# A graph layer on one core: the second product's bias is copied into PSUM by ScalarE, and the product moves behind the selection products

### Which function is being tuned?

```python
w = silu(rbf @ We1 + be1) @ We2 + be2          # per edge, 64 -> 128 -> 128
m = w * (h[src] @ Wlin)                        # per edge, gathered by source node
agg = segment_sum(m, dst, num_segments=6250)   # edges come sorted by dst
out = silu(agg @ Wn1 + bn1) @ Wn2 + bn2        # per node
x = layernorm(x + (h + out))                   # h is x
```

### Which lines change?

One bias product ahead of the loop makes the bias rows in a PSUM bank, and ScalarE keeps them in `bias_rows` in SBUF. In every step but the last two, once VectorE has read a `w_ps` bank, ScalarE copies the kept rows into that bank (`seed`), ahead of its copy of the parts. From the third supertile on the second product has no bias product and adds to what ScalarE wrote. In TensorE's step the second product of the next supertile now stands behind the sum of the parts and the selection products, directly ahead of `window_parts`.

```diff
+        bias_rows = sb("bias_rows", [P, TILES * H], F32)
...
+            act.wait_ge(bias_made, 1)
+            act.activation(bias_rows[:, :], h1_ps[0][:, :], ACT.Copy).then_inc(bias_kept, 1)
+
+            def seed(n, place):
+
+                act.wait_ge(msg_ready, n + 1)
+                act.wait_ge(bias_kept, 1)
+                act.activation(w_ps[place][:, :], bias_rows[:, :], ACT.Copy).then_inc(w_seeded, 1)
...
                     act.activation(pick_sb[:, :], pick_ps[:, 0:PICK_COLS], ACT.Copy).then_inc(pick_copied, 1)
+                if to_come(it, j) > 2:
+                    seed(n, j % 2)
                 act.wait_ge(part_ready, n + 1)
...
+            pe.matmul(h1_ps[0][:, :], ones3[:, :], split_rows[:, 0, :], start=True, stop=True).then_inc(bias_made, 1)
...
-                if not at_first(it, j, 2):
+                if at_first(it, j, 2):
+                    pe.wait_ge(bias_kept, 1)
+                else:
                     pe.wait_ge(silu_done, nth(it, j))
...
             def second_product(it, j):
                 pe.wait_ge(silu_done, nth(it, j) + 1)
-                if not at_first(it, j, 2):
-                    pe.wait_ge(msg_ready, nth(it, j) - 1)
-                with_bias(w_ps[j % 2], 0, [h1_sb[:, j % 2, t * P:(t + 1) * P] for t in range(TILES)],
-                          We2_sb[:, :], w_ready)
+                if at_first(it, j, 2):
+                    with_bias(w_ps[j % 2], 0, [h1_sb[:, j % 2, t * P:(t + 1) * P] for t in range(TILES)],
+                              We2_sb[:, :], w_ready)
+                    return
+                pe.wait_ge(w_seeded, nth(it, j) - 1)
+                for t in range(TILES):
+                    last = pe.matmul(w_ps[j % 2][:, t * H:(t + 1) * H], h1_sb[:, j % 2, t * P:(t + 1) * P],
+                                     We2_sb[:, :], start=False, stop=(t == TILES - 1), skip_group_check=True)
+                last.then_inc(w_ready, 1)
...
-                if left_over > 1:
-                    second_product(it, j + 1)
                 if raw(it, j + 1):
                     raw_turn(j + 1)
                 if not at_first(it, j, 1):
                     window_sum(nth(it, j) - 1, 1 - j % 2)
                 if units_at(it, j):
                     pick_units(*units_at(it, j))
+                if left_over > 1:
+                    second_product(it, j + 1)
                 window_parts(it, j)
```

More of the change, by code:

```diff
@@ L178, in build_gnn_layer @@
         raw_ready = sem("raw_ready")
+        bias_made = sem("bias_made")
+        bias_kept = sem("bias_kept")
+        w_seeded = sem("w_seeded")
         pick0_stored = sem("pick0_stored")
```

### Where does the old version spend its time?

One profiled execution on the slowest core, in us unless ns is written; L12 is line 12 of the kernel. 1 busy time (PEld: TensorE's weight loads), 2 busy tenths in 40 slices (PEclk: granted clock), 3 DMA queues, 4 the chain that ended last, 5 costly groups with the idle time before them and its releaser, 6 DMA issues.

```text
span 1888.6 us, 38817 instructions
## 1 busy us (share of the span) xinstructions
PE 1746.0 (92%) x11915; PEld 1256.1 (67%) x12117; DVE 1407.6 (75%) x2238; ACT 451.5 (24%) x954; POOL 1411.1 (75%) x1488
## 2 busy tenths in 40 slices
PE   7879999999999989999999999989999999999896
PEld 6656767676666667676666666656767666666674
DVE  6777777777777687877777777777777777777773
ACT  4112222222122222222222222223222222222323
POOL 7767777777777777777777777777777777777775
PEclk9889999999999999999999999999999999999998
DMA  7923332332332332333232323323332332333331
GB/s 256 145 69 98 97 97 86 98 98 81 91 96 88 98 108 82 97 92 98 87 98 85 98 82 91 98 86 109 99 96 82 92 96 86 98 92 92 95 93 47
DMA packets 95906, 183.15 MB, mean 97 GB/s; under 512 B 46054, under 2 KB 47340, under 8 KB 95724
## 3 DMA queue, kind: packets, MB, share of 16 engines
q0 software_dynamic: 47360, 97.09, 18.8%
q1 hardware_dynamic: 41904, 81.77, 13.1%
q10 hardware_dynamic: 6588, 3.61, 1.3%
HBM read 175.93 MB, written 6.49 MB: 97 GB/s over the span
## 4 chain that ended last, share of the span: by engine, by line
PE 89%; issue 5%; ACT 2%; DVE 2%; DMA 0%; ACTq 0%; DVEq 0%
PE pick_ps L704 22%; PE w_ps L633 21%; PE pick_ps L706 20%; PE h_ps L644 11%; PE part_ps L662 7%; PE w_ps L631 3%; PE agg_ps L672 3%; PE pick_ps L715 1%; ACT pick_sb L559 1%; PE h_ps L759 1%; DVE stats L950 1%; ACT hl_y L588 0%; DMA bias<-in_bn 0%; DVE hl_y L945 0%; ACT hl_hi L518 0%
## 5 line engine op out<-in xcount | busy, mean ns | idle before, releaser
L458 POOL DMA_INDIRECT hl_src<-hl_table,idx_sb x1464 | 1386.9, 947 | 455.8 <-issue 436.7
L898 DVE TENSOR_TENSOR hot_ring<-src_bc,const_ps 128x1024 fp32r<-128x1024 int32 (+1 forms) x825 | 950.4, 1196 | 2.4 <-issue 0.3
L704 PE MATMUL pick_ps<-hot_ring,hl_hi 128*128 128x512 f32 x1617 | 673.2, 416 | 0.2 <-DVE hot_ring L898 0.2
L706 PE MATMUL pick_ps<-hot_ring,hl_lo 128*128 128x512 f32 x1617 | 636.0, 393 | 0.0
L633 PE MATMUL w_ps<-We_sb,h_sb 128*128 128x128 f32 x3224 | 429.9, 277 | 32.1 <-issue 27.8
L633 PEld LDWEIGHTS w_ps<-We_sb,h_sb 128*128 128x128 f32 x3224 | 432.6, 195 | 11.2
L916 DVE TENSOR_TENSOR msg_sb<-w_ps,hl_src 128x512 f32<-128x512 f32 x403 | 276.2, 685 | 209.0 <-DMA hl_src<-hl_table,idx_sb 173.0
L563 ACT ACTIVATE part_sb<-part_ps 128x128 f32<-128x128 f32 x403 | 111.4, 277 | 1088.0 <-PE part_ps L662 1072.7
L704 PEld LDWEIGHTS pick_ps<-hot_ring,hl_hi 128*128 128x128 f32 x1617 | 306.2, 189 | 60.8 <-DVE hot_ring L898 9.4
L706 PEld LDWEIGHTS pick_ps<-hot_ring,hl_lo 128*128 128x128 f32 x1617 | 305.7, 189 | 52.4
L530 ACT ACTIVATE h_sb<-h_ps,be_sb 128x512 f32<-128x512 f32 x403 | 275.8, 685 | 163.8 <-PE h_ps L644 163.8
(11 more groups left out here) (82 smaller groups left out, 299.3 us busy)
## 6 DMA issues: line engine op xcount, KB each, us to landing
rbf_sb<-in_rbfT SPq DMA_DIRECT2D x101, 512.0 KB
hl_src<-hl_table,idx_sb POOLq DMA_INDIRECT x1464
src_bc<-picked_src SPq DMA_DIRECT2D x66, 256.0 KB, 3.9
xT_sb<-in_xT SPq DMA_DIRECT2D x7, 448.0 KB, 7.0
hl_y<-in_x_rows SPq DMA_DIRECT2D x1, 3136.0 KB, 12.4
hl_table<-hl_y SPq DMA_DIRECT2D x12, 256.0 KB, 8.5
idx_sb<-in_srcT SPq DMA_DIRECT2D x101, 8.0 KB
out<-hl_y ACTq DMA_DIRECT2D x3, 512.0 KB
```

The costliest lines, as they stand in the source:

```text
L458: pool.indirect_dma_start(hl_src[:, out_slot, t * H:(t + 1) * H], None, table[:, :], bass.IndirectOffsetOnAxis(ap=slot_tile, axis=0)).then ...
L704: pe.matmul(pick_ps[:, 0:PICK_COLS], hl_hi[:, b * H:(b + 1) * H], hot, start=(b == 0), stop=False)
L706: last = pe.matmul(pick_ps[:, 0:PICK_COLS], hl_lo[:, b * H:(b + 1) * H], hot, start=False, stop=(b == NBLK - 1))
L898: dve.tensor_tensor(hot_ring[:, hot_place(u):hot_place(u) + b1 - b0, :], src_bc[:, src_buf(u), :].unsqueeze(1).to_broadcast(shape), node_i ...
```

### How long did it take before?

| what | value |
|---|---|
| time, median of 3 runs | 1894.12 us (1894.06 to 1895.49) |
| the profiled execution's own time | 1890.41 us |
| its span | 1888.6 us |
| TensorE products busy | 1746.0 us (92%) |
| TensorE weight loads busy | 1256.1 us (67%) |
| VectorE busy | 1407.6 us (75%) |
| ScalarE busy | 451.5 us (24%) |
| GpSimd busy | 1411.1 us (75%) |
| mean granted clock of TensorE | 0.987 |

### Faster or slower?

The edit hardly moved the run time (+0.28%).

| | before | after |
|---|---|---|
| median | 1893.5 us (12 runs) | 1899.28 us (12 runs, 1896.17 to 1901.24) |
| ratio to before | | 1.0028, 95% interval 1.0020 to 1.0035 |
| profiled execution, its span | 1890.41 us, 1888.6 us | 1900.84 us, 1899.0 us |
| from the 376th message to the end of the span | 137.26 us | 142.34 us |
| TensorE products busy | 1746.0 us (92%) | 1735.1 us (91%) |

The change makes the kernel 0.28% slower. "The n-th message" is VectorE's product of the n-th supertile; the trace has them in order. A "round" is the twelve supertiles of one pass of the loop body, and a "node stop" one of the places where TensorE leaves the supertiles to do the node part.

A forecast was written before the change was run, and what follows sets the result against it. The prediction took GpSimd's gathers, not TensorE, to bound the kernel. From 1894 us it took 3 us for the early waits and added 1 us for the bias rows: about 1892 us, range 1884 to 1899 us.

The forecast's parts named there:

- no change as the likeliest outcome: Whole kernel: same time given 0.47, faster 0.30, slower 0.23.
- GpSimd sets the pace of most of the span: First to last gather: gathers and the gaps between them fill 1842.7 us of the 1888.6 us span.
- TensorE sets the time only at the start and behind the last gathers: Whole span: TensorE has a small reserve against GpSimd, so its pace counts only at the two ends.
- the forecast's own estimates, 55 and some 50 us: Twelve supertiles: GpSimd's forty-four gathers make about 55 us; TensorE, where not held up, takes some 50 us.
- its way to slower: Some 40 supertiles at start and end: the uncovered copy costs 0.34 us in each, giving 1907 us; slower given 0.23.
- A pair of supertiles gains 0.46 and loses 0.55 us, so TensorE's pace hardly moves: TensorE's loop: no bias product gains 0.46 us a pair; the wait for ScalarE's uncovered copy loses about 0.55 us.
- the 0.23 us between the starts of the bias product and the product behind it: TensorE, each supertile: taken as the bias product's cost, 93 us in 403 supertiles, mostly becoming idle time before gathers.
- ScalarE's copy is cheap, as ScalarE is mostly idle: ScalarE's added copy: cheap, as ScalarE idles three quarters of the span.
- VectorE gets the sum earlier, which shortens the early waits: Start: GpSimd's early waits for VectorE, about 9 us in all, may shorten by some us.
- The 3 us that the forecast took off for this: Start: the saving in the early waits, 3 us in the sum.
- the 1 us that was added for making the bias rows: Ahead of the loop: making the bias rows costs about 1 us.

### Why was the prediction wrong?

The forecast was 1892 us, between 1884 and 1899 us, with no change as the likeliest outcome; the kernel took 1899.28 us. The main cause: at its new place the second product no longer covers ScalarE's copy of the parts, and TensorE waits for that copy; in the last 137 us, where TensorE and not GpSimd sets the time, this costs more than the missing bias product gains, and the stretch grows by about 5 us. With the second product put back at its old place in the last two rounds (of twelve supertiles each) and behind them only, the kernel took 0.9996 of the time before (0.9987 to 1.0005), where the change took 1.0028. With the new place kept and the copy covered again, by making the sum of the parts behind the first selection products, the stretch is back at 137.0 us.

The stretch from the 376th message to the end, beside the ratio measured (the 376th message is VectorE's product of the 376th supertile, where TensorE's last stop for node work inside the loop begins):

| kernel | 376th message to end | against before | ratio |
|---|---|---|---|
| before | 137.3 us | | |
| before, one early load later in its queue | 137.5 us | +0.2 us | 1.0005 |
| the change, two traces | 142.3, 141.6 us | +5.1, +4.3 us | 1.0028, 1.0024 |
| the change, the same load later | 141.8 us | +4.5 us | 1.0021 |
| bias rows copied, old place | 134.9 us | -2.4 us | 0.9986 |
| the change, sum behind the first selection products | 137.0 us | -0.2 us | 1.0007 |
| the change, old place at the end only | 136.7 us | -0.6 us | 0.9996 |

One per mille is 1.9 us, so this stretch accounts for each of these ratios to within some 1.5 us. With the new place alone and the bias product kept it is 147.0 us, 9.7 us longer, in a kernel that is 71 us slower: there TensorE sets the pace all along.

- **GpSimd sets the pace of most of the span: right.** With the new place the kernel after a node stop falls back further, to 9.9 us behind the kernel before at the 315th message, and is 5.0 us behind again at the 345th: GpSimd's pace takes the difference back. With the bias rows copied and the second product at its old place, a round in which TensorE sets the pace takes 49.95 us where before it took 51.49 us, and yet the kernel gained only 0.14%.
- **TensorE sets the time only at the start and behind the last gathers: wrong, and the step that failed.** The last stop for node work inside the loop holds TensorE up by some 14 us (18.3 us between two messages that are else some 4 us apart). Against GpSimd's 54.9 us for a round TensorE makes up 54.9 - 51.5 = 3.4 us (by the forecast's own estimates, 55 and some 50 us, it would be 5 us), and only 27 supertiles follow, two and a quarter rounds. So TensorE sets the time from that stop on, 120 us before the last gather is issued; VectorE waits for no gather behind it. The sum of the prediction had no term for this stretch; it had priced a loss there only as its way to slower, 13.6 us for start and end together.
- **A pair of supertiles gains 0.46 and loses 0.55 us, so TensorE's pace hardly moves: right in mechanism, mis-sized.** With the bias product gone a pair gains 0.26 us (51.49 to 49.95 us in a round of six pairs), and by the new place it loses 0.42 us (49.95 to 52.46 us), so the round grows by 1.0 us. The gain was read from the 0.23 us between the starts of the bias product and the product behind it; taking the bias product away shortens the work by 0.12 us, as the first weights of the second product were loaded under it: from the first weight load of a second product to that of the sum behind it took 1.01 us with the bias product and 0.89 us without. The Trainium skill says of this, in "TensorE: Matmul & The Clock Gate", section "Step-by-step: what each phase is for", that the next tile's weights load while this tile's matmul runs; by that rule a short product in front of a weight load is partly free, and the traces agree (1.01 and 0.89 us).
- **ScalarE's copy is cheap, as ScalarE is mostly idle: right in the loop, wrong in the last steps.** ScalarE does its work one after the other in the program's order, and at the end it stands between TensorE's products. (In the loop, with the copied rows and the old place, no product waits for them in the round from the 25th to the 37th message, where TensorE sets the pace.) ScalarE and TensorE products in order of time, the last steps before:

```profile
1876.26 0.42 PE L662 MATMUL part_ps<-msg_sb,onehot 128*32 128x128 f32 x8 [0.92 <-DVE onehot L861]
1876.30 1.28 ACT L530 ACT_TABLE_LOAD   x1 [1.05 <-DVE hl_y L968]
...
1877.59 0.69 ACT L530 ACTIVATE h_sb<-h_ps,be_sb 128x512 f32<-128x512 f32 x1
...
1878.56 1.05 PE L633 MATMUL w_ps<-We_sb,h_sb 128*128 128x128 f32 x8
```

and after:

```profile
1884.10 0.43 PE L686 MATMUL part_ps<-msg_sb,onehot 128*32 128x128 f32 x8 [0.95 <-DVE onehot L885]
1884.14 1.28 ACT L534 ACT_TABLE_LOAD   x1 [1.05 <-DVE hl_y L992]
...
1885.43 0.69 ACT L534 ACTIVATE h_sb<-h_ps,be_sb 128x512 f32<-128x512 f32 x1
1886.02 0.59 ACT L548 ACTIVATE w_ps<-bias_rows 128x512 f32<-128x512 f32 x1
...
1886.86 0.41 PE L696 MATMUL agg_ps<-fold,part_sb 128*128 128x32 f32 x2 [2.34 <-ACT part_sb L578]
1887.10 1.98 PE L674 MATMUL w_ps<-We_sb,h_sb 128*128 128x128 f32 x8
```

  Before, the second product waits for a table load and the silu, and starts 2.3 us behind the parts (1876.26 to 1878.56). After, the bias copy, the copy of the parts and the sum stand in front of it as well, and it starts 3.0 us behind them (1884.10 to 1887.10). With the rows copied and the old place kept, where the bias copy alone is added in front, it starts 2.7 us behind. After the change it then takes 1.98 us in place of 1.05 us, as TensorE's clock has fallen (below).
- **VectorE gets the sum earlier, which shortens the early waits: not seen.** The 3 us that the forecast took off for this did not come. GpSimd's waits for messages are 64 after and 33 before; less the gap of 0.30 us that every gather has, they add up to 13.2 us after and 9.2 us before, but to 15.3 us in the kernel before with one load moved in its queue. Up to the 376th message the change was 5.3 us later in the traces, and that same kernel without the change 5.6 us. That the change costs something at the start isn't shown. Nor is the 1 us that was added for making the bias rows: the first message came at 29.3 us after and 30.6 us before, and between 29.2 and 31.3 us in all traces.

By parts, the last stretch grew by 5.1 us: 1.5 at the node stop (0.5 in the second trace), 1.2 from there to the 396th message, 1.8 between the 400th and the last message, 1.5 behind the last, and 0.8 were saved between the 396th and the 400th. The 3.3 us behind the 400th message are not the new place's alone: with the rows copied and the old place kept it is 2.0 us, with the new place and the bias product 3.5 us. What tells the kernels apart is the part up to the 400th, where the copied rows at the old place save 4.4 us and the change loses 1.8 us.

### What carries over to other kernels?

When one engine sets the pace of the loop, ask from where on it no longer does: a stop that the other engine hasn't the time to make up moves that point far ahead of the last item of the pacing engine's work, and a change is priced in the stretch behind it. Moving work away from between a producer and its consumer on one engine also moves away the cover of whatever another engine does in between; price that wait before the gain. And a small product's cost is what its absence saves, not the distance between its start and the next one's.

### What was not expected of the hardware?

- In the last 10 us of the span TensorE's granted clock is lower after than before. The windows show the stretch, its length, busy us (instructions) of PE, PEld, DVE, ACT and POOL, the granted clock and the DMAs; before and then after:

```profile
1878.60:1888.60 10.00, 4.07 (x36) 2.81 (x34) 2.96 (x12) 2.41 (x5) 0.00 (x0) 0.73 0.03 8
```

```profile
1889.00:1899.00 10.00, 4.14 (x26) 2.44 (x25) 2.67 (x10) 2.41 (x5) 0.00 (x0) 0.50 0.02 7
```

  A clock of 0.50 is the lower level, 1.2 GHz. Ahead of it TensorE had waited 2.34 us for the copy of the parts, at a granted clock of 1.00 (1884.00 to 1886.80); in the 2.2 us behind that wait (to 1889.00) it is 0.59. Before, it waited 1.65 us there. From the last message to the end it took 9.9 us in place of 8.4 us, and 9.3 to 10.0 us in every trace with any part of the change, those with the copied rows alone and with the new place alone among them, each at a clock of 0.50 in its last 10 us. In both traces without any part of it, it is 8.4 us, at 0.73 and 0.74. From the last parts to the silu of the node part behind them it is 2.19 us before and 2.97 us after, and from that silu to the end 5.4 us in both, so some 0.8 of the 1.5 us lie in the last products, at the lower clock. The Trainium skill has this gate in "TensorE: Matmul & The Clock Gate", section "What's actually happening": the clock has two states and follows how busy the engine has been lately. The traces agree that there are two levels: 1.00 in the 10 us ahead of the first window, 0.50 in the second. What makes it fall here was not varied by itself.
- GpSimd's pace differs between executions of the same work: from the 121st gather to the last it took 1248.5 to 1250.7 ns a gather in the traces where it sets the pace of most of the span, 3 us over 1359 gathers.
